# A decoder layer on one core: late pad blocks, first exponentials ahead of the first weights, the last mixture on VectorE, whole weight blocks, and a new order in GpSimd's step

## The chip, the cores and the metric

One core of one Trainium2 chip runs the whole layer as one program. The metric is device time in microseconds (us) of one execution; the kernel before has a median of 726.94 us over three runs (722.2 to 727.7). The engines are TensorE (PE, with its weight loads PEld), VectorE (DVE), ScalarE (ACT), GpSimd (POOL) and SyncE (SP, which only issues DMAs here).

## What is computed

Sixteen tiles of 128 tokens with 256 features go through a layer of three parts: linear and windowed self-attention mixed by a gate, cross-attention over a context, and a mixture of 32 experts (4 chosen per token) with a shared expert. After each part the sum with its input is normalised.

```python
h = layernorm(x, ln_g, ln_b)
lin_out = linear_attention(h)            # elu + 1 features
win_out = window_attention(h, rel_bias)  # 65 offsets, 16 heads
gate = sigmoid(relu(concat(lin_out, win_out, h) @ wg1 + bg1) @ wg2 + bg2)
a = (gate * lin_out + (1 - gate) * win_out) @ wo + bo + x
x1 = layernorm(x + a)
x2 = layernorm(x1 + cross_attention(x1, ctx))
scores = sigmoid(x2 @ router.T)          # 2 of 4 groups by score + bias, then 4 experts
routed = sum(w[t, e] * down[e] @ (silu(gate[e] @ x2[t]) * (up[e] @ x2[t])) for e in topk(t))
out = layernorm(x2 + routed + shared_expert(x2))
```

## The kernel before

Every engine has its own instruction stream, written out by hand as a loop over steps `i`; in step `i` each helper works on tile `i - lag`. Semaphores order the engines. Nothing is scheduled by a planner: what stands first in a stream runs first, and what waits holds up everything behind it on that engine. Float32 values are split into a high and a low float16 part, so most products are three matmuls (high by high, high by low, low by high).

**Stage one, self-attention (0 to 269 us).** At its end the last tile (15) goes through a chain: ACT's tanh gate `gt_`, then on POOL `ma` (gate times difference), `mb` and `mhi` (plus the sum, in both precisions) and `mlo` (low part), then PE's `out_proj`, DVE's `yt_` and `st2` (statistics), POOL's `pow2` (reciprocal root) and `x1` (normalise). Beside it the first two or three tiles of stage two are prepared ("front": x1, projections of q, k, v). A barrier of all engines ends the stage; the first instructions of the next start at 271.18 us.

**Stage two, cross-attention and routing (271 to 538 us).** ACT takes the exponentials (`exps`, four groups of four heads a tile), DVE the minima and low parts, PE the products, POOL low parts, powers and scatters. Routing runs on DVE once per pair of tiles. Beside it the weights of the 32 experts are loaded, two blocks of 128 x 768 a step (`expert(n, 0)`, `expert(n, 1)` on SP, into the tile `east`), split on ACT (`we_high`, line 1425) and POOL (`we_low`, line 1355) into the float16 tiles `we_hi` and `we_lo`. SP loads a block into its buffer only when `we_low` of the block before in that buffer is done. The split goes by pieces: three of 256 columns for k = 0, one of 256 and one of 512 for k = 1, so that the parts lie in five tensors. The host arranges the weights by these pieces. SP also loads the context of tile n (`context`, tile `cst`, shown as front<-in_ctx_t) behind the block of the same step; the first one to be loaded here is tile 2. Its high part is made by ACT (`c_high`), its low part by POOL (`c_low`, line 1344), and PE's `k_proj` and `v_proj` wait for the latter. POOL's step begins with three scatters of token rows to the experts' rows in DRAM (line 1384; the fourth stands at the step's end), then `we_low`, `pow_` (lines 1368 and 1370, for which DVE's `x2` at line 1597 waits), `c_low`, `we_low`, low parts.

**Stage three, experts (538 to 680 us).** 95 tiles of 128 rows: 32 by expert, then 63 by a table. SP gathers a tile's rows from DRAM (line 2035, hT<-x_rows), 15 tiles ahead; PE transposes (line 2258), multiplies by gate and up (2209, or 2240 by table) and down (2269); POOL scatters the result (2051). Rows that no token fills are written beforehand by pad blocks of 128 rows, one per expert, copied by SP in `pad_rows` (register load 1297, DMA 1301): 16 before the gathers begin, 8 ahead of the ninth gather and 8 ahead of the sixteenth. A semaphore for each group of eight experts is waited for ahead of the gathers 0, 8, 16 and 24. The gathers as a whole wait until every scatter of stage two has landed.

**Stage four (680 to 724 us)** adds each token's four results and normalises. The change does not touch it.

## Time and profile before

| | us |
|---|---|
| median of the three runs | 726.94 |
| the profiled execution, from launch to end | 725.46 |
| its span, first to last instruction | 723.7 |
| busy in it: PE, DVE, ACT, POOL | 607.6, 540.5, 534.7, 517.3 |

A row of a timeline gives the start, the duration, the engine, the line of the kernel, the operation, what is written and read, the shape, how many instructions were merged (x4), and in brackets how long the engine stood idle before it and what ended that. "front" is one memory region that holds many small tiles, so context, x1 and others all carry that name; lines tell them apart.

### The profile page before, as it was taken

What the parts mean: (1) busy time and instruction counts of PE and PEld (TensorE: products, weight loads), DVE (VectorE), ACT (ScalarE), POOL (GpSimd) and SP (SyncE); (2) the same over time, 40 slices, a digit from 0 to 9 for tenths busy, and PEclk for the clock granted to TensorE, in tenths of its full rate; (3) what the DMA queues carried; (4) which work ended last, traced back from release to release, by engine and by line L of the source; (5) the groups of instructions that cost most, each with busy time, mean ns of one, the idle gap of its engine ahead of it and who ended that gap; (6) DMA issues with size and microseconds to landing.
All of it is one profiled execution on the core that took longest, in us unless ns stands there. A gap on an engine that the chain in (4) does not pass through costs nothing. (4 is left out here: it accounts for less than half of the span.)

```text
span 723.7 us, 23948 instructions
## 1 busy us (share of the span) xinstructions
PE 607.6 (84%) x7764; PEld 518.6 (72%) x7764; DVE 540.5 (75%) x2070; ACT 534.7 (74%) x1555; POOL 517.3 (71%) x666
## 2 busy tenths in 40 slices
PE   1899999999999757887787788797868999999394
PEld 1678898898788646676666566676758898898272
DVE  2988998898888434778898898867864777676374
ACT  3789999999999537997898997966425776777122
POOL 4767899999999863564788788656642777677574
PEclk9999999999999775998999998968988999999788
DMA  8320000001000003133344544523477656663394
GB/s 295 106 54 2 3 3 3 2 17 53 3 3 2 3 1 108 54 104 106 119 137 149 153 133 138 185 82 102 134 212 198 194 143 213 186 196 111 100 330 163
DMA packets 53640, 77.77 MB, mean 107 GB/s; under 512 B 8456, under 2 KB 42512, under 8 KB 52880
## 3 DMA queue, kind: packets, MB, share of 16 engines
q1 hardware_dynamic: 42768, 56.50, 26.5%
q0 software_dynamic: 7632, 16.87, 6.6%
q10 hardware_dynamic: 3120, 2.88, 1.2%
q8 instruction: 65, 1.06, 0.6%
q14 instruction: 55, 0.45, 0.2%
HBM read 48.62 MB, written 27.49 MB: 105 GB/s over the span
## 5 line engine op out<-in xcount | busy, mean ns | idle before, releaser
L2051 POOL DMA_INDIRECT y_rows<-front,ix x95 | 93.6, 986 | 50.9 <-DVE ix L2155 25.6
L557 ACT ACTIVATE sc<-sc,mn 128x128 f32<-128x128 f32 x256 | 82.6, 416 | 2.4 <-DVE mn L768 2.4
L2076 ACT ACTIVATE gT<-bank 128x512 f16<-128x512 f16 x95 | 56.4, 595 | 32.2 <-DVE eh_lo L2159 22.3
L1384 POOL DMA_INDIRECT x_rows<-rows,slot_ix x64 | 64.5, 1008 | 21.7 <-issue 17.3
L1451 ACT ACTIVATE scx<-bank,mnx 128x128 f32<-128x128 f32 x256 | 74.7, 450 | 4.5 <-DVE mnx L1542 4.4
L1355 POOL TENSOR_TENSOR we_lo<-east,we_hi 128x256 f16<-128x256 f32 (+1 forms) x80 | 59.4, 768 | 10.2 <-ACT we_hi L1425 10.0
L768 DVE CUSTOM_DVE_ANT_0 sc<-bank,rel 128x128 f32<-128x128 f32 x256 | 57.6, 286 | 0.8 <-issue 0.5
L1548 DVE TENSOR_TENSOR pTx_lo<-bank,pTx_hi 128x512 f16<-128x512 f32 x64 | 43.6, 682 | 13.2 <-ACT pTx_hi L1459 13.2
L1815 PE MATMUL bank<-ident,scx 128*128 128x128 f32 x256 | 46.6, 314 | 5.5 <-ACT scx L1451 4.8
L777 DVE TENSOR_TENSOR pT_lo<-bank,pT_hi 128x512 f16<-128x512 f32 x64 | 43.2, 676 | 5.2 <-ACT pT_hi L564 5.0
L1459 ACT ACTIVATE pTx_hi<-bank 128x512 f16<-128x512 f32 x64 | 41.9, 659 | 5.1 <-PE bank L1815 5.1
L2151 DVE COPY front<-bank 128x256 f32<-128x256 f32 x63 | 26.8, 425 | 22.8 <-PE bank L2269 21.6
L1542 DVE TENSOR_REDUCE mnx<-bank 128x4 f32<-128x512 f32 x64 | 41.9, 670 | 2.0 <-PE bank L1805 1.6
L960 PE MATMUL bank<-hT,w_hi 128*128 128x128 f16 x384 | 41.9, 223 | 1.2 <-POOL hT L367 0.9
L2258 PE MATMUL bank<-ident,hT 128*128 128x128 f16 x380 | 37.3, 221 | 6.0 <-DMA hT<-x_rows 6.0
L564 ACT ACTIVATE pT_hi<-bank 128x512 f16<-128x512 f32 x64 | 38.5, 603 | 4.5 <-PE bank L919 4.2
L919 PE MATMUL bank<-ident,sc 128*128 128x128 f32 x256 | 39.4, 277 | 1.1 <-DVE k_lo L758 1.1
L2240 PE MATMUL bank<-we_hi,gT 128*128 x252 | 37.8, 273 | 1.5 <-ACT gT L2076 1.2
L1815 PEld LDWEIGHTS bank<-ident,scx 128*128 128x128 f32 x256 | 31.6, 159 | 8.1 <-ACT scx L1451 7.7
L1425 ACT ACTIVATE we_hi<-east 128x256 f16<-128x256 f32 (+1 forms) x80 | 34.2, 548 | 2.8 <-DMA east<-in_experts 2.8
L1805 PE MATMUL bank<-front 32*128 32x256 f16 x384 | 29.2, 295 | 8.0 <-PEq L1132 5.4
L1361 POOL TENSOR_TENSOR aox<-ao,aox 128x256 f16<-128x256 f32 x16 | 10.7, 668 | 34.9 <-ACT aox L1465 34.9
(309 smaller groups left out, 2443.9 us busy)
## 6 DMA issues: line engine op xcount, KB each, us to landing
east<-in_experts SPq DMA_DIRECT2D x32, 384.0 KB, 3.5
hT<-x_rows SPq DMA_DIRECT2D x95, 129.0 KB, 2.2
rows<-xhl SPq DMA_DIRECT2D x16, 512.0 KB, 4.6
hT<-y_rows SPq DMA_DIRECT2D x16, 512.0 KB, 5.2
x_rows<-pad_block SPq DMA_DIRECT2D x32, 129.0 KB, 2.7
wst<-in_wcat SPq DMA_DIRECT2D x8, 256.0 KB, 7.0
front<-in_ctx_t SPq DMA_DIRECT2D x16, 128.0 KB, 3.4
out<-fin ACTq DMA_DIRECT2D x16, 128.0 KB, 5.0
```

The costliest lines, as they stand in the source:

```text
L557: done = act.activation(sc[:, g, j], sc[:, g, j], ACT.Exp, bias=mn[:, n % 2, g, j:j + 1], scale=-1.0)
L768: dve.tensor_tensor_reduce(out=sc[:, g, j], in0=sc_bank[g][:, j * P:(j + 1) * P], in1=rel[:, g, j], scale=-1.0, scalar=-NEG, op0=ALU.add, ...
L777: dve.tensor_tensor(pT_lo[:, g % 2], pT_bank[g][:].rearrange("p (h k) -> p h k", h=GH), pT_hi[:, g % 2], ALU.subtract).then_inc(pT_rd[g], 1)
L960: last = pe.matmul(room[u][:, m * P:(m + 1) * P], w[:, k, col + m * P:col + (m + 1) * P], hT[:, n, hp, k], start=t == 0 and not bias, stop ...
L1355: pool.tensor_tensor(pair(shared.we_lo, piece, n), arrived(piece), pair(shared.we_hi, piece, n), ALU.subtract).then_inc(we_lo_done[k], 1)
L1384: pool.indirect_dma_start(shared.x_rows, bass.IndirectOffsetOnAxis(ap=slot_ix[:, n, k:k + 1], axis=0), rows4[:, q, k], None).then_inc(shar ...
L1451: done = act.activation(scx[:, g, j], sc_bank[g][:, j * P:(j + 1) * P], ACT.Exp, bias=mnx[:, n % 2, g, j:j + 1], scale=-1.0)
L1459: act.activation(pTx_hi[:, g % 2], pT_bank[g][:].rearrange("p (h k) -> p h k", h=GH), ACT.Copy).then_inc(xpThi_r[g], 1)
L1548: dve.tensor_tensor(pTx_lo[:, g % 2], pT_bank[g][:].rearrange("p (h k) -> p h k", h=GH), pTx_hi[:, g % 2], ALU.subtract).then_inc(xpT_rd[g ...
L1815: last = pe.transpose(pT_bank[g][:, j * P:(j + 1) * P], scx[:, g, j], ident[:])
L2051: pool.indirect_dma_start(c.y_rows, bass.IndirectOffsetOnAxis(ap=ix[:, n % IX], axis=0), yo[:, n % YO], None, bounds_check=NDEST - 1, oob_ ...
L2076: act.activation(gT[:, n % U], GT_BANK[n % len(GT_BANK)], ACT.Copy).then_inc(gt_r, 1)
```

## The change

- **Weights by whole blocks.** `we_high` and `we_low` split a block of 768 columns in one instruction each instead of three (or two); `we_hi` and `we_lo` are one tensor each, 768 columns per expert, and the host leaves the weights in that order. PE takes its operands by `gate_up` and `down` from the new place, with the same matmuls.
- **First exponentials.** The first block's `we_high` moves on ACT from ahead of the first exponentials to behind all sixteen of them, and its `we_low` on POOL to the end of that step. SP loads the context of tile 2 ahead of the first block.
- **Last mixture.** For tile 15 `ma`, `mb`, `mhi`, `mlo` and `x1` run on DVE instead of POOL. Two low parts of the front (`xk_low(1)`, `x1_low(2)`) move on DVE from ahead of the last `yt_` and `st2` to behind them.
- **GpSimd's step.** After two of the scatters come `c_low` and `pow_`, then the third scatter and the weights' low parts.
- **Late paddings.** 20 pad blocks before the gathers, none ahead of the ninth, 12 ahead of the sixteenth.
- PE waits for the last low part of the weights ahead of stage three.

```diff
-PIECES = ((0, 1, 2), (3, 4))
-LATE_PADS = {8: (16, 24), 15: (24, 32)}
+EARLY_PADS = 20
...
@@ DVE, stage one
                         if i == NB + 6:
+                            last_ma(NB - 1)
+                            last_mb(NB - 1)
+                            last_mhi(NB - 1)
+                            last_mlo(NB - 1)
                             xv_low(1)
                             xq_low(1)
+                        if i == NB + 7:
                             xk_low(1)
                             x1_low(2)
+                            last_x1(NB - 1)
...
+                    def last_mb(n):
+                        s = n % 2
+                        dve.wait_ge(mixa, n + 1)
+                        dve.wait_ge(lsum_r, n + 1)
+                        wait(dve, mixlo_r, n - 1)
+                        dve.tensor_tensor(mix[:, s], gt[:, s], lsum[:, s], ALU.add).then_inc(mixb, 1)
...
@@ SP, stage two
                 def expert(n, k):
                     if live(n):
-                        wait(sp, we_lo_done[k], len(PIECES[k]) * n)
+                        wait(sp, we_lo_done[k], n)
                         sp.dma_start(east[:, k], experts[:, n, k]).then_inc(we_in[k], 16)
...
+                context(FRONT)
                 for i in range(NB + 7):
                     expert(i - 2, 0)
                     spread_rows(i - 7)
                     expert(i - 4, 1)
-                    context(i)
-                pad_rows(sp, mybir.EngineType.SP, 0, 16)
+                    if i > FRONT:
+                        context(i)
+                pad_rows(sp, mybir.EngineType.SP, 0, EARLY_PADS)
...
@@ POOL, stage two
                 def we_low(n, k):
                     if live(n):
-                        for j, piece in enumerate(PIECES[k]):
-                            pool.wait_ge(we_hi_done[k], len(PIECES[k]) * n + j + 1)
-                            pool.tensor_tensor(pair(shared.we_lo, piece, n), arrived(piece), pair(shared.we_hi, piece, n), ALU.subtract
-                                               ).then_inc(we_lo_done[k], 1)
+                        pool.wait_ge(we_hi_done[k], n + 1)
+                        pool.tensor_tensor(of_expert(shared.we_lo, n, k), east[:, k], of_expert(shared.we_hi, n, k), ALU.subtract).then_inc(we_lo_done[k], 1)
...
                     scatter(i - 10, 1)
                     scatter(i - 10, 2)
+                    c_low(i - 3)
+                    pow_(i - 6)
                     scatter(i - 10, 3)
-                    we_low(i - 4, 0)
-                    pow_(i - 6)
-                    c_low(i - 3)
+                    if i > 4:
+                        we_low(i - 4, 0)
                     we_low(i - 6, 1)
                     xhl_low(i - 6)
                     x1_low(i)
                     ao_low(i - 5)
                     scatter(i - 9, 0)
+                    if i == 4:
+                        we_low(0, 0)
...
@@ ACT, stage two
                     xv_high(i - 4)
-                    we_high(i - 4, 0)
+                    if i > 4:
+                        we_high(i - 4, 0)
...
                     exps(i - 4, 3)
+                    if i == 4:
+                        we_high(0, 0)
...
@@ SP, stage three
         for n in range(NT):
-            if n in LATE_PADS:
-                pad_rows(*LATE_PADS[n])
+            if n == G:
+                pad_rows(EARLY_PADS, NE)
...
@@ expert weights as PE reads them
-    E = (c.we_hi, c.we_lo)
+    def gate_up(part, e, k):
+        return (c.we_hi, c.we_lo)[part][:, bass.ds(e, EW)].rearrange("p (m k w) -> p m k w", m=3, k=KT)[:, 0:2, k]
```

On POOL, one step in the middle of stage two stands as follows in the kernel before (aox: low part of the attention's output; x_rows: the scatters; we_lo: weights; xvar and xrstd: the power; front<-front: the context's low part; xhl and front<-xs: low parts):

```order
L1361 TENSOR_TENSOR aox<-ao,aox 128x256
L1384 DMA x_rows<-rows,slot_ix 69760x258 x4
L1355 TENSOR_TENSOR we_lo<-east,we_hi 128x256 x3
L1368 TENSOR_SCALAR xvar<-xmv 128x1
L1370 TENSOR_TENSOR xrstd<-xvar,neghalf 128x1
L1344 TENSOR_TENSOR front<-front 128x256
L1355 TENSOR_TENSOR we_lo<-east,we_hi 128x256
L1355 TENSOR_TENSOR we_lo<-east,we_hi 128x2x256
L1375 TENSOR_TENSOR xhl<-xs,xhl 128x256
L1349 TENSOR_TENSOR front<-xs,front 128x256
```

And the same step on POOL in the changed kernel:

```order
L1392 TENSOR_TENSOR aox<-ao,aox 128x256
L1415 DMA x_rows<-rows,slot_ix 69760x258 x3
L1377 TENSOR_TENSOR front<-front 128x256
L1399 TENSOR_SCALAR xvar<-xmv 128x1
L1401 TENSOR_TENSOR xrstd<-xvar,neghalf 128x1
L1415 DMA x_rows<-rows,slot_ix 69760x258
L1387 TENSOR_TENSOR we_lo<-east,we_hi 128x768 x2
L1406 TENSOR_TENSOR xhl<-xs,xhl 128x256
L1382 TENSOR_TENSOR front<-xs,front 128x256
```

The context's low part and the power moved ahead of the last scatter and of all weights; the five pieces became two blocks that stand together.

On ACT, stage two begins like this before (we_hi<-east: a block's high part; scx: exponentials; pTx_hi: high part of the transposed weights; front<-front: the context's high part):

```order
L1413 ACTIVATE front<-xs 128x256
L1425 ACTIVATE we_hi<-east 128x256 x3
L1413 ACTIVATE front<-xs 128x256
L1408 ACTIVATE front<-front 128x256
L1451 ACTIVATE scx<-bank,mnx 128x128 x12
L1459 ACTIVATE pTx_hi<-bank 128x512 x2
L1451 ACTIVATE scx<-bank,mnx 128x128 x4
L1419 ACTIVATE front<-bank 128x512
L1438 ACTIVATE front<-bank 128x256
L1459 ACTIVATE pTx_hi<-bank 128x512
L1425 ACTIVATE we_hi<-east 128x256 x3
```

And on ACT in the changed kernel:

```order
L1447 ACTIVATE front<-xs 128x256 x2
L1442 ACTIVATE front<-front 128x256
L1484 ACTIVATE scx<-bank,mnx 128x128 x12
L1492 ACTIVATE pTx_hi<-bank 128x512 x2
L1484 ACTIVATE scx<-bank,mnx 128x128 x4
L1458 ACTIVATE we_hi<-east 128x768
L1453 ACTIVATE front<-bank 128x512
L1471 ACTIVATE front<-bank 128x256
L1492 ACTIVATE pTx_hi<-bank 128x512
L1458 ACTIVATE we_hi<-east 128x768
```

The first block's high part moved behind the sixteen exponentials; only three short instructions now separate it from the second block's.

On DVE, stage one ends like this in the changed kernel (gt, mix, mix_hi, mix_lo: the last mixture; front: low parts of the front; yt and mv: sum and statistics of tile 15; xs: its normalised result):

```order
L827 TENSOR_TENSOR gt<-gt,ldif 128x256
L834 TENSOR_TENSOR mix<-gt,lsum 128x256
L848 TENSOR_TENSOR mix_hi<-gt,lsum 128x256
L841 TENSOR_TENSOR mix_lo<-mix,mix_hi 128x256
L877 TENSOR_TENSOR front<-bank,front 128x16x16
L865 SCALAR_TENSOR_TENSOR front<-bank,front 128x256
L811 SCALAR_TENSOR_TENSOR yt<-xs,bank 128x256
L818 BN_STATS stats<-yt 128x6
L821 BN_AGGR mv<-stats 128x2
L871 SCALAR_TENSOR_TENSOR front<-bank,par,front 128x2x128 x2
L857 TENSOR_TENSOR front<-xs,front 128x256
L853 TENSOR_SCALAR xs<-yt,mv,rstd 128x256
```

Before, the first four and the last of these stood on POOL, and the rows of lines 871 and 857 stood ahead of that of line 811.

## Rows read from the trace of the kernel before

**Rows 1.** Busy time by stretch: us, PE, PEld, DVE, ACT, POOL, clock, DMA, GB/s

```profile
300.00:331.00 31.00, 24.28 (x357) 19.37 (x356) 24.18 (x71) 30.59 (x95) 18.63 (x30) 1.00 0.33 95
...
380.40:408.00 27.60, 21.92 (x298) 17.89 (x298) 25.04 (x80) 24.23 (x76) 22.34 (x31) 0.94 0.47 145
```

**Rows 2.** Timeline of DVE in a steady step: normalising stage two's result

```profile
409.24 0.54 DVE L1597 TENSOR_SCALAR xs<-bank,xmv,xrstd 128x256 f32<-128x256 f32 x1 [1.25 <-POOL xrstd L1370]
```

**Rows 3.** Timeline of PE: transposes of the tiles 8, 15 and 16

```profile
551.92 0.38 PE L2258 MATMUL bank<-ident,hT 128*128 128x128 f16 x4 [2.00 <-DMA hT<-x_rows]
...
563.59 0.38 PE L2258 MATMUL bank<-ident,hT 128*128 128x128 f16 x4 [1.32 <-DMA hT<-x_rows]
...
564.80 0.39 PE L2258 MATMUL bank<-ident,hT 128*128 128x128 f16 x4
```

**Rows 4.** Timeline of POOL at the end of stage one, tile 15

```profile
261.63 0.73 POOL L383 TENSOR_TENSOR gt<-gt,ldif 128x256 f32<-128x256 f32 x1 [1.22 <-ACT gt L601]
...
263.91 0.96 POOL L421 TENSOR_TENSOR mix_lo<-mix,mix_hi 128x256 f16<-128x256 f32 x1
...
268.15 1.23 POOL L457 TENSOR_SCALAR xs<-yt,mv,rstd 128x256 f32<-128x256 f32 x1
```

**Rows 5.** Timeline of DVE there, a low part of the front

```profile
263.93 0.41 DVE L826 TENSOR_TENSOR front<-xs,front 128x256 f16<-128x256 f32 x1
```

**Rows 6.** A line's durations, ns min/median/max: DVE's sum of two group maxima

```profile
L1614 DVE TENSOR_TENSOR gsum<-g x8: 174/536/589, 323.2 to 516.0; 128x8 f32<-128x8 f32 x8
```

**Rows 7.** Timeline of SP's queue, first weight block

```profile
271.18 0.33 SPq L1315 DMA_DIRECT2D east<-in_experts  x1
```

**Rows 8.** Timeline of ACT at the start of stage two

```profile
275.99 3.18 ACT L1451 ACTIVATE scx<-bank,mnx 128x128 f32<-128x128 f32 x12
...
280.56 1.14 ACT L1451 ACTIVATE scx<-bank,mnx 128x128 f32<-128x128 f32 x4
...
285.69 3.20 ACT L1451 ACTIVATE scx<-bank,mnx 128x128 f32<-128x128 f32 x12
```

**Rows 9.** The tile east: landing of its 32 loads

```profile
DMA to landing us min/median/max: 3.2/3.5/5.1
```

**Rows 10.** Groups by form, 284 to 460 us: busy us, mean ns, idle before

```profile
L1425 ACT ACTIVATE we_hi<-east 128x256 f16<-128x256 f32 x52 | 21.5, 525 | 0.0
...
L1425 ACT ACTIVATE we_hi<-east 128x512 f16<-128x512 f32 x13 | 9.5, 729 | 0.0
...
L1355 POOL TENSOR_TENSOR we_lo<-east,we_hi 128x256 f16<-128x256 f32 x51 | 33.0, 671 | 7.6 <-ACT we_hi L1425 7.4
...
L1355 POOL TENSOR_TENSOR we_lo<-east,we_hi 128x512 f16<-128x512 f32 x12 | 13.8, 1151 | 0.0
```

**Rows 11.** Timeline of POOL in a steady step: power and context's low part

```profile
408.25 0.23 POOL L1368 TENSOR_SCALAR xvar<-xmv 128x1 f32<-128x1 f32 x1
...
409.11 0.66 POOL L1344 TENSOR_TENSOR front<-front 128x256 f16<-128x256 f32 x1
```

**Rows 12.** Timeline of POOL: one scatter of results

```profile
563.17 0.98 POOL L2051 DMA_INDIRECT y_rows<-front,ix  x1 [0.30 <-issue]
```

**Rows 13.** Timeline of PE in the step of rows 2: first product of k_proj

```profile
409.92 0.58 PE L1759 MATMUL bank<-front,w_hi 128*128 128x128 f16 x4 [1.95 <-POOL front L1344]
```

**Rows 14.** The power, line 1370: who waited for it (us, times)

```profile
  DVE xs L1597: 6.8, 6
```

**Rows 15.** Timeline of SP's queue: pads and gathers

```profile
522.83 11.43 SPq L1301 DMA_DIRECT2D x_rows<-pad_block  x16
538.56 3.66 SPq L2035 DMA_DIRECT2D hT<-x_rows  x8
543.03 6.14 SPq L1301 DMA_DIRECT2D x_rows<-pad_block  x8
...
559.67 2.50 SPq L2035 DMA_DIRECT2D hT<-x_rows  x5
```

**Rows 16.** Timeline of ACT in a steady step: high part of a first block

```profile
401.07 1.15 ACT L1425 ACTIVATE we_hi<-east 128x256 f16<-128x256 f32 x3
```

More of the change, by code:

```diff
@@ L1283, in cross_attention, with of_expert @@
         layer = expert_layer(nc, c, st, consts, out)
[L1285 to L1292 removed]
+        def of_expert(part, n, k):
+            return part[:, (2 * n + k) * EW:(2 * n + k + 1) * EW]
         def pad_rows(eng, kind, first, end):
@@ L1423, in we_high @@
                         act.wait_ge(we_in[k], 16 * (n + 1))
-                        for piece in PIECES[k]:
-                            act.activation(pair(shared.we_hi, piece, n), arrived(piece), ACT.Copy).then_inc(we_hi_done[k], 1)
+                        act.activation(of_expert(shared.we_hi, n, k), east[:, k], ACT.Copy).then_inc(we_hi_done[k], 1)
                 def xk_high(n):
@@ L1916, in _ @@
                 pe.wait_ge(xpv_rd, NB)
+                for k in range(2):
+                    pe.wait_ge(we_lo_done[k], NB)
                 layer.on_tensor(pe, lambda bank: bank is room["SD"] and pe.wait_ge(emptied["SD"], NCH))
@@ L2212, in products @@
             return done
-        owners = [e * EI for e in range(NE)]
+        owners = [e * EW for e in range(NE)]
         def tile(i, s, h):
@@ L2268, in tile @@
                 for t, (x_, y_) in enumerate(((0, 0), (1, 0), (0, 1))):
[L2269 removed]
+                    done = pe.matmul(DN_BANK[n % 2][:, 0:D].rearrange("p (h w) -> p h w", h=2), H[x_][:, n % U], down(y_, e),
                                      start=t == 0, stop=t == 2)
```

56 lines of the change are left out of this document (35 added, 21 removed).

## The prediction, made before the changed kernel had run

> **What bounds the kernel now.** The page's line of slices splits the span into stages. For each place that the change touches I then read three views: the busy time of a stretch, to see which engine has no room; the timelines, for who stands idle and for whom; and SP's queue, for when loads leave. Three facts carry the forecast.
>
> Early in stage two ACT is the bound: between 300 and 331 us it is busy 30.59 of 31.00 us [rows 1]. From 353 us on the steps repeat in pairs of 27.60 us, four times, and DVE is the fullest with 25.04 us [rows 1]. Of its 2.56 us of rest, 1.25 is one wait for POOL's power [rows 2]; the rest is mostly the short gaps between instructions that depend on each other. ACT (24.23) and POOL (22.34) have more room. So a wait taken from DVE shortens a pair, one taken from ACT alone does not. In stage three PE is the bound, 1.21 us from one tile to the next (564.80 less 563.59), but it has two holes at the start, 2.00 and 1.32 us, both ended by a gather [rows 3].
>
> **Part 1, the last mixture.** Now POOL's four operations run from 261.63 to 264.87 (263.91 plus 0.96), 3.24 us, and after PE, statistics and power the normalising ends the stage at 269.38 (268.15 plus 1.23) [rows 4]. A DVE operation of this shape takes 0.41 us [rows 5]; four, three of which wait for an earlier one, are about 1.8, a gain of 1.4. Two things take from it. In that gap POOL now does tile 14's `x1`, 1.23 us by the same row [rows 4], while DVE wants two SBUF inputs; a DVE operation of that kind is stretched from 0.174 to a median of 0.536 us where POOL works [rows 6]. One block of up to 1.0 leaves 0.4. And the two low parts that now stand behind the last statistics (three operations of about 0.41 on DVE [rows 5], then PE's transposes and ACT's copy of that tile, together about 2.4 us) replace power and `x1` (2.3 us) as the stage's last work, so the faster `x1` gains nothing. Gain 0.4 to 1.4; I take **-0.8**.
>
> **Part 2, the start of stage two.** Counted from the stage's first instruction at 271.18 [rows 7], ACT now begins the exponentials at +4.81, behind the first weights, and the next tile's at +14.51 (285.69) [rows 8]. Without the block ahead the exponentials need only the context, which is loaded first: +3.2 for the shortest landing of a load [rows 9], about +3.5 with its copy, 1.3 earlier. The sixteen exponentials with the copies between them take 5.71 us (275.99 to 281.70, 280.56 plus 1.14) [rows 8], to +9.2. Now comes the first block: ACT 0.9 and POOL 1.6 us (worked out in part 3), to +11.7. Only then may SP load the second block into that buffer, which lands 3.2 to 3.5 later [rows 9], at +15. ACT's stream has that block's high part ahead of the next context, the last transposed group and the next tile's exponentials: with 0.9 for it and about 1.0 for these, the exponentials start near +16.9 instead of +14.51. So the exponentials that were freed first are paid back, with interest, by a wait for the second block: +2.4 by this row, +1.6 if the pieces overlap as they do now. I take **+2.0**. PE and DVE wait for ACT here, so nothing covers it.
>
> **Part 3, whole blocks.** Pieces of 256 and 512 columns take 0.525 and 0.729 us on ACT, 0.671 and 1.151 on POOL [rows 10]; 256 more columns cost 0.20 and 0.48. A block of 768 should take 0.93 on ACT and 1.63 on POOL. A tile's two blocks now cost ACT 31.0 us over 13 tiles, 2.38, and will cost 1.87: at most 0.5 us less, and about 0.2 if one counts that ACT overlaps the pieces. Where ACT is the bound (290 to 331, nearly four tiles) I take 0.25 a tile, **-1.0**; later it is not the bound and I take nothing. POOL saves 0.6 a tile by durations (4 x 0.671 + 1.151 is 3.84, against 3.26), which it has no need of.
>
> **Part 4, GpSimd's step.** In an odd step POOL begins the power at 408.25 without having been idle, so its input was already there [rows 11]; ahead of it stood a scatter and three pieces of weights. Their removal, about 1.3 (a scatter with its issue, as the results' in [rows 12]) and 2.0 us (3 x 0.671, [rows 10]), less the context's 0.66 [rows 11], brings the power some 2.6 us forward, more than the 1.25 that DVE waits [rows 2]. The context's low part comes about 4 us forward, more than the 1.95 that PE's `k_proj` waits [rows 13]; ACT and DVE wait behind PE there, so this frees ACT too. In the even steps DVE does not wait and there is nothing to win; POOL itself will wait for the statistics, with a scatter behind it that has a whole step to spare. Over the stage DVE's wait is 6.8 us in six places [rows 14]; five are in the paired steps, 6.3 us.
>
> Against that: a block holds POOL for 1.63 us where a piece held it 0.67, and DVE's operations with two SBUF inputs stand until POOL's instruction ends, as the 0.174 that became 0.536 shows [rows 6]. A pair of tiles has four blocks. If DVE meets every one and waits half of it instead of half of a piece, that is 4 x 0.5 us, 2.0 a pair; if it meets none, the present stretching (0.36 in this one line) goes. I take one meeting in five: 0.4 a pair. Five pairs of 1.25 less 0.4 make **-4.3**, with bounds of -7.9 (1.25 plus 0.33 a pair) and +3.8 (1.25 less 2.0).
>
> The Trainium skill's page "SBUF — State Buffer", section "Who interferes with whom", says that VectorE and GpSimd share one port pair as an exclusive lock held for a whole instruction, and that a VectorE instruction with two SBUF inputs contends with GpSimd's reads. The trace agrees with the blocking (0.536 against 0.174). Taken to the letter it speaks for the upper end of that cost, and by it the sum would be up to 8 us higher.
>
> **Part 5, the late pads.** Now SP issues eight gathers from 538.56, 0.46 us apart, then eight pads in 6.14 us, 0.77 each, and the ninth gather only at 549.28 or so; PE stands 2.00 us for it [rows 3, 15]. Without those pads the ninth leaves at 542.3 and has landed long before, so PE goes on at 549.92 instead of 551.92. Seven more tiles at 1.21 bring it to the sixteenth at 558.4; now it got there at 562.27 and stood 1.32 more [rows 3]. For SP the fifteen gathers end at 545.5, twelve pads with their register load need 0.8 and 12 x 0.77, and the sixteenth gather leaves at 555.5 instead of 559.67 [rows 15]; with the 3.8 it takes to reach PE now it is there at 559.4. PE's sixteenth tile then starts 4.2 us earlier than 563.59. If the gather were in time, 5.2; if it landed later or PE kept the pace of now, 2.5. I take **-4.1**. The four more early pads cost nothing as long as the scatters cover them: sixteen took 11.43, 0.71 each, so twenty end at 537.1 and SP waits until 538.56 anyway [rows 15]. If that cover were gone, each pad is 0.7 on the path. POOL's scatter of results, 1.28 us a tile [rows 12], is slower than PE's 1.21 and falls behind by 0.07 a tile, 1.6 over the 23 tiles by expert that are left; eight output buffers hold that.
>
> The other edits are taken as nothing: PE has the same matmuls from another address, and its new wait is for weights that were ready long before.
>
> **Sum.** -0.8 + 2.0 - 1.0 - 4.3 - 4.1 = -8.2 us. Against the profiled execution's 725.46 that is **717.3 us**, 1.1% less; that execution lies 1.5 below the median of the three runs (726.94), against which it is 1.3% less. About 1%, 7.3 us, is what a measurement of this kernel can tell from no change.
>
> **Rivals.**
> *The blocks take back what the new order gives.* DVE meets POOL's longer instructions in every pair, part 4 is +1 instead of -4.3: 722.6 us. For it: DVE has hardly any gaps, so something of it is always due. Against it: the scatters, now between power and weights, read no tile that DVE wants.
> *The weights' load becomes ACT's wait, slower.* SP loads the next block when the low part before it is done, now by 408.25 [rows 11], and ACT wants it half a pair after 401.07, at 414.9 [rows 16]: 6.6 us, 3.1 more than the median landing [rows 9]. In the new order the low part ends 1.2 us later (0.66 + 0.86 ahead, less 0.3 of the merger), in even steps also later by POOL's wait for the statistics, perhaps 1, and a shorter pair takes 0.4 more. That leaves 0.5 to 1.5 us, so from a landing of about 4.5 us on ACT stands in every step with the exponentials behind it. At 1.2 us, twice what the longest landing of 5.1 gives, in each of 13 steps and with part 4's gain lost, the sum is -3.9 + 15.6: 737 us. Against it: ACT has no idle time ahead of the blocks from 284 to 460 us [rows 10], and the median landing is 3.5.
> *The late pads only move the hole.* The sixteenth gather lands behind twelve pads as late as 563: part 5 is -0.5, the time 720.9. Against it: 0.77 a pad is read from this queue.
>
> **How the numbers follow.** The forecast holds 0.60, the blocks 0.20, the late hole 0.08, the load 0.12. The forecast's own range is 711.5 to 721: all parts at their good ends are -14, at their moderate bad ends -4.5. The blocks' rival reaches 724.5. Between 711.5 and 724.5 lies four fifths; left out are the load's rival and what goes still better. Three quarters of the forecast (0.45) ends more than 1% below 725; the rest of it, the blocks and the late hole are within 1% (0.43); slower is the load (0.12).
>
> **What would show it.** Part 1: DVE's `yt_` of tile 15 near 265 and the next stage's first instruction near 270.4. Part 2: the first exponentials 3.5 us after that, and ACT idle some 3 us for the second block. Part 3: blocks near 0.9 and 1.6 us. Part 4: no wait of DVE for the power in the odd steps, pairs of 26.7 us; PE no longer waiting for the context. Part 5: no hole at tile 8, one under 1.5 us at tile 15. ACT waiting for east in the steady steps would make it wrong, and so would pairs of 27.6 us.

## The result and the profile after

The changed kernel is slower: 749.12 us median against 725.2 for the kernel before, ratio 1.032 (95% interval 1.029 to 1.036). One of its ten runs, 756.15 us, fell in a slower state and is left out of the ratio. The prediction was 717.3. The profiled execution took 743.45 us, 18.0 more than that of before, and its span is 741.6 instead of 723.7.

| stretch | before, us | after, us | difference | predicted |
|---|---|---|---|---|
| up to stage two's first instruction | 271.18 | 268.61 | -2.6 | -0.8 (part 1) |
| from there to the power of tile 3 | 66.8 | 68.5 | +1.7 | +1.0 (parts 2, 3) |
| power of tile 3 to power of tile 15 | 169.4 | 189.4 | **+20.0** | -4.3 (part 4) |
| from there to the first gather | 31.2 | 33.5 | +2.3 | 0 |
| first gather to the end | 185.1 | 181.6 | -3.5 | -4.1 (part 5) |

Four of the five lines are within 2.4 us of the forecast. The +2.3 of the fourth lies on the way to the last scatter: DVE's second `wpick` took 2.38 us (at 528.04) where it took 1.27 before (508.93), and the last scatter landed after 5.21 us instead of 3.90. The loss is in the repeating steps of stage two. One pair of steps took 27.60 us before [rows 1]; one of the changed kernel takes 32.26 (columns as in [rows 1]):

```profile
368.54:400.80 32.26, 26.06 (x302) 20.66 (x298) 27.99 (x81) 24.03 (x70) 21.52 (x25) 0.76 0.40 124
```

DVE is busy 2.95 us longer for the same 80 or so instructions, and PE's granted clock (1.00 is 2.4 GHz, 0.50 is 1.2 GHz) is 0.76 on average instead of 0.94. The timeline of DVE in that pair (the sum of two group maxima, stage two's normalising, the places from PE's counts, the statistics):

```profile
383.14 3.78 DVE L1650 TENSOR_TENSOR gsum<-g 128x8 f32<-128x8 f32 x1
...
387.24 0.54 DVE L1633 TENSOR_SCALAR xs<-bank,xmv,xrstd 128x256 f32<-128x256 f32 x1
...
397.34 0.23 DVE L1698 TENSOR_TENSOR slots<-bank,count 128x64 f32<-128x64 f32 x1 [1.24 <-PE bank L1904]
...
399.75 0.43 DVE L1624 BATCH_NORM_STATS2 xstats<-bank 128x6 f32<-128x256 f32 x1 [1.10 <-PE bank L1795]
```

POOL at the same time, and at the next power:

```profile
381.76 0.57 POOL L1401 TENSOR_TENSOR xrstd<-xvar,neghalf 128x1 f32<-128x1 f32 x1
382.52 1.09 POOL L1415 DMA_INDIRECT x_rows<-rows,slot_ix  x1 [0.19 <-issue]
383.64 3.24 POOL L1387 TENSOR_TENSOR we_lo<-east,we_hi 128x768 f16<-128x768 f32 x2
...
400.49 0.22 POOL L1399 TENSOR_SCALAR xvar<-xmv 128x1 f32<-128x1 f32 x1 [3.83 <-DVE xmv L1627]
```

The sum of 128x8, 0.17 us by itself, began at 383.14, beside a scatter and half a microsecond ahead of POOL's blocks, and ended at 386.92, just behind the second block (383.64 plus 3.24 is 386.88). This happened in four of the eight pairs, 3.61 to 3.79 us each time; in the others the sum took 0.17 to 0.83. The power that DVE wanted was there since 382.33, but the normalising stood behind the sum until 387.24. PE and ACT wait for it:

```profile
387.84 0.40 PE L1795 MATMUL bank<-front,w_hi 128*128 128x128 f16 x4 [3.09 <-DVE xs L1633]
...
393.40 0.61 PE L1803 MATMUL bank<-ident,aox 128*128 128x128 f16 x4
```

```profile
387.82 0.42 ACT L1511 ACTIVATE xhl<-xs 128x256 f16<-128x256 f32 x1 [3.46 <-DVE xs L1633]
...
397.43 0.20 ACT L1522 ACTIVATE rt_e<-bank 128x32 f32<-128x32 f32 x1 [2.49 <-PE bank L1893]
```

Then the clock, in two stretches of that pair:

```profile
380.40:388.40 8.00, 4.25 (x74) 3.66 (x69) 7.79 (x20) 4.54 (x15) 6.00 (x8) 1.00 0.33 102
388.40:402.40 14.00, 13.07 (x124) 9.58 (x121) 11.17 (x44) 10.15 (x29) 7.09 (x10) 0.54 0.31 95
```

After a stretch in which PE was busy 4.25 of 8.00 us, the clock is at its lower level (0.5, 1.2 GHz) for most of 14 us in which PE is hardly idle (13.07 busy): four transposes take 0.61 us (0.39 at the full clock, in the kernel before at 379.22), and DVE and ACT wait for PE 1.24, 1.10 and 2.49 us where the counts, the projection and the router's products are late. Not every pair looks like this: the two low stretches that begin between 410 and 450 us last 3 us each. In the kernel before the low stretch of this pair was 3 us, right behind PE's wait of 1.96 for the context (the next pair's is in [rows 13]):

```profile
382.31 0.59 PE L1759 MATMUL bank<-front,w_hi 128*128 128x128 f16 x4 [1.96 <-POOL front L1344]
```

```profile
382.40:383.40 1.00, 1.00 (x11) 1.00 (x11) 1.00 (x3) 0.71 (x2) 1.00 (x2) 0.50 0.82 320
...
385.40:386.40 1.00, 1.00 (x24) 0.98 (x22) 1.00 (x3) 1.00 (x4) 0.00 (x0) 0.99 0.78 283
```

The Trainium skill's page "TensorE: Matmul & The Clock Gate", section "Part 1: The HAM clock gate", says that the throttled state is the default and that activity releases it. The trace agrees for the fall, which came behind little activity in both kernels; for the release it agrees in the kernel before, while in the changed kernel 13.07 us of work in 14.00 did not yet bring the full clock back.

### The profile page after: what moved, and what is told of

It is laid out like the page before. It is cut to its first block and busy times, and to the rows that moved or that the text cites. A ratio compares the mean times of both kernels' runs of the same rounds, so it can differ in the third digit from the quotient of the medians.

```text
span 741.6 us, 23851 instructions
## 1 busy us (share of the span) xinstructions
PE 620.1 (84%) x7764; PEld 526.6 (71%) x7764; DVE 561.5 (76%) x2075; ACT 531.7 (72%) x1507; POOL 506.8 (68%) x613
## 5 line engine op out<-in xcount | busy, mean ns | idle before, releaser
L1387 POOL TENSOR_TENSOR we_lo<-east,we_hi 128x768 f16<-128x768 f32 x32 | 52.1, 1649 | 11.4 <-ACT we_hi L1458 11.0
L1584 DVE TENSOR_TENSOR pTx_lo<-bank,pTx_hi 128x512 f16<-128x512 f32 x64 | 43.6, 682 | 15.1 <-ACT pTx_hi L1492 15.0
L1851 PE MATMUL bank<-ident,scx 128*128 128x128 f32 x256 | 49.2, 328 | 1.7 <-ACT scx L1484 1.6
L1492 ACT ACTIVATE pTx_hi<-bank 128x512 f16<-128x512 f32 x64 | 40.4, 634 | 4.6 <-PE bank L1851 4.6
L1841 PE MATMUL bank<-front 32*128 32x256 f16 x384 | 33.0, 321 | 12.0 <-DVE front L1592 6.1
L1399 POOL TENSOR_SCALAR xvar<-xmv 128x1 f32<-128x1 f32 x16 | 3.6, 223 | 48.5 <-DVE xmv L1627 48.5
L1841 PEld LDWEIGHTS bank<-front 32*128 32x128 f16 x384 | 19.2, 107 | 23.8 <-issue 20.4
L1851 PEld LDWEIGHTS bank<-ident,scx 128*128 128x128 f32 x256 | 33.8, 168 | 2.9 <-ACT scx L1484 2.7
```

The lines of the kernel that those rows point to most:

```text
L1387: pool.tensor_tensor(of_expert(shared.we_lo, n, k), east[:, k], of_expert(shared.we_hi, n, k), ALU.subtract).then_inc(we_lo_done[k], 1)
L1584: dve.tensor_tensor(pTx_lo[:, g % 2], pT_bank[g][:].rearrange("p (h k) -> p h k", h=GH), pTx_hi[:, g % 2], ALU.subtract).then_inc(xpT_rd[g ...
L1841: done = pe.matmul(sc_bank[j][:, m * 2 * P:(m + 1) * 2 * P], qq[r, s, m], kk[r, s, m].rearrange("p b t -> p (b t)"), start=t == 0, stop=t ...
L1851: last = pe.transpose(pT_bank[g][:, j * P:(j + 1) * P], scx[:, g, j], ident[:])
```

## The experiments

Times are medians; a ratio is to the kernel before on the same chip, with its 95% interval. The kernel before took 724.1 to 726.5 us on the chips of the runs, so between chips medians are compared only to some 2 us. "Three pairs" is the time from the power of tile 5 to that of tile 11, and DVE's busy time and PE's granted clock in that stretch. "Pieces" and "blocks" say how POOL makes the weights' low parts, as before or as in the change; "old" and "new order" mean POOL's step. A number alone ("as 3") is an experiment's, and "context early" or "power early" is one of the two moves of the new order.

| kernel | us | ratio | three pairs | DVE | clock |
|---|---|---|---|---|---|
| before | 725.2 | | 82.81 | 74.63 | 0.92 |
| after | 749.1 | 1.032 (1.029 to 1.036) | 95.37 | 85.34 | 0.79 |
| 1 pieces, new order | 741.7 | 1.027 (1.021 to 1.034) | 94.52 | 82.31 | 0.75 |
| 2 blocks, old order | 723.6 | 0.999 (0.996 to 1.002) | 81.19 | 76.53 | 0.94 |
| 3 pieces, old order | 719.6 | 0.993 (0.990 to 0.996) | 82.50 | 75.37 | 0.94 |
| 4 after, sum by reduction | 739.4 | 1.021 (1.018 to 1.024) | 91.17 | 77.96 | 0.79 |
| 5 as 3, context early | 734.7 | 1.011 (1.005 to 1.016) | 91.19 | 76.38 | 0.76 |
| 6 as 3, power early | 736.5 | 1.016 (1.011 to 1.021) | 90.00 | 85.96 | 0.85 |
| 7 as 1, low parts first | 766.1 | 1.058 (1.050 to 1.066) | 102.55 | 75.30 | 0.73 |
| 8 as 1, three reductions | 736.6 | 1.015 (1.011 to 1.020) | 92.72 | 80.17 | 0.74 |
| 9 after, PE filled | 747.2 | 1.032 (1.024 to 1.039) | 98.63 | 86.80 | 0.79 |
| 10 as 5, PE filled | 732.3 | 1.011 (1.003 to 1.018) | 89.21 | 78.28 | 0.86 |
| 11 as 3, three reductions | 719.6 | 0.993 (0.991 to 0.996) | 82.54 | 73.75 | 0.92 |
| 12 as 2, three reductions | 714.8 | 0.986 (0.979 to 0.992) | 79.97 | 72.98 | 0.91 |
| 13 as 5, PE paced | 725.5 | 1.000 (0.998 to 1.002) | 85.48 | 76.25 | 0.86 |
| 14 as 3, first exponentials undone | 719.7 | 0.992 (0.989 to 0.994) | 81.09 | 73.97 | 0.94 |
| 15 as 12, first exponentials undone | 715.0 | 0.986 (0.984 to 0.989) | 80.40 | 73.39 | 0.89 |

**1. Pieces on GpSimd, new order.**

```diff
+PIECES = (((0, 256), (256, 512), (512, 768)), ((0, 256), (256, 768)))
...
-                        pool.tensor_tensor(of_expert(shared.we_lo, n, k), east[:, k], of_expert(shared.we_hi, n, k), ALU.subtract).then_inc(we_lo_done[k], 1)
+                        for a, b in PIECES[k]:
+                            pool.tensor_tensor(of_expert(shared.we_lo, n, k)[:, a:b], east[:, k, a:b], of_expert(shared.we_hi, n, k)[:, a:b], ALU.subtract
+                                               ).then_inc(we_lo_done[k], 1)
```

The waits of SP and PE for these parts count pieces likewise.

> The changed kernel, but GpSimd makes the weights' low parts in pieces again (3 x 256 columns for the first block, 256 and 512 for the second), in the changed kernel's order; ScalarE keeps whole blocks. Theory L (the lock): the loss is VectorE's sum of two group maxima, a 128x8 operation that took 3.78 us in the changed kernel because it stood until two blocks of 1.65 us, back to back, had ended; with pieces of 0.67 it takes at most 1.3, the pairs of steps go from 32.26 us to 27.6 or less, and the time to 716 to 726 us. Theory O (the order): the loss is GpSimd's wait of up to 5.9 us at the power, with all weights and low parts queued behind it; the order is the same here, so pairs stay at 31 us or more and the time at 740 or more.

741.7 us and pairs of 31.5: in theory O's range, far outside L's. The sum hardly stands now (0.41 to 0.44 us in the four pairs, let in when the scatter ends), but the next operations do; the copy of the picks is one (minimum, median, maximum in ns):

```profile
L1653 DVE TENSOR_TENSOR gsum<-g x8: 171/425/490, 322.4 to 532.2; 128x8 f32<-128x8 f32 x8
...
L1662 DVE COPY grep<-gtop x8: 170/1346/3544, 325.3 to 532.7; 128x4 f32<-128x4 f32 x8
```

Shorter instructions alone shorten little of what VectorE stands (DVE is busy 82.31 us in three pairs instead of 85.34): five pieces follow each other without a gap, and the copy of 3544 ns stood until six of POOL's instructions had ended.

**2. Whole blocks, old order.** Scatter, first block, power, context, second block, as before.

```diff
-                    c_low(i - 3)
-                    pow_(i - 6)
                     scatter(i - 10, 3)
                     if i > 4:
                         we_low(i - 4, 0)
+                    pow_(i - 6)
+                    c_low(i - 3)
```

> The changed kernel with whole blocks, but GpSimd's step in the order of before (third scatter, first block, power, context's low part, second block). Theory L: one block at a time can now meet VectorE's sum, with power and context between the two: 0.5 to 1.7 us a pair more than before, pairs of 28 to 29.5 us, time 724 to 735 us. Theory O: everything that GpSimd queued behind the power is back in its place: pairs of 27.6, time 719 to 723.

723.6 us, 25.5 less by the order alone and just above theory O's range. The pairs are 27.06 us (81.19 by three), although DVE is busy 0.6 us longer in each than before: theory L's 28 to 29.5 fails, and in this order blocks cost the pairs nothing. The whole is still 4 us behind kernel 3, and this is lost behind the pairs: from the power of tile 11 to that of tile 15 it takes 59.5 us here and 55.7 there.

**3. Both undone.** The diffs of 1 and 2 together.

> The changed kernel with both undone: pieces on GpSimd and the old order of its step. What is left is the last mixture on VectorE, the first exponentials, ScalarE's whole blocks and the late pads. Both theories: stage two's first instruction at 268.6 us as in the changed kernel (2.6 earlier), stages three and four 3.5 shorter (185.1 to 181.6), pairs of 27.6; 718 to 722 us, against 725 before.

719.6 us, as expected; the order costs 22 us with pieces (741.7 less 719.6) and 25.5 with blocks.

**4. The sum by a reduction**, in the changed kernel.

```diff
-                        dve.tensor_tensor(gsum[:, :, 0:NGRP], g8[:, :, :, 0], g8[:, :, :, 1], ALU.add).then_inc(group_step, 1)
+                        dve.tensor_reduce(gsum[:, :, 0:NGRP], g8[:, :, :, 0:2], AX_X, ALU.add).then_inc(group_step, 1)
```

> The changed kernel with one instruction exchanged: VectorE's sum of two group maxima, an addition of two inputs, is made by a reduction over the same two columns, one input. Theory L: the operation takes 0.2 to 0.3 us instead of 3.78 in the pairs, VectorE's normalising comes some 3 us earlier, PE does not stand 3.09 us there; other two-input operations and the copy behind it may meet the blocks instead, so 727 to 738 us. Theory O: an exchange on VectorE changes nothing, 745 to 752.

739.4 us. One instruction of 128x8, exchanged, gives 9.7 us back, which theory O excludes; theory L's 727 to 738 is just missed too:

```profile
L1650 DVE TENSOR_REDUCE gsum<-g x8: 170/170/171, 321.1 to 529.3; 128x8 f32<-128x16 f32 x8
```

DVE's time in three pairs falls from 85.34 to 77.96, but the three pairs shorten only by 4.2 of the 12.6 us lost (95.37 to 91.17), and the clock stays 0.79. So the held sum is one part, and another is left. (The Trainium skill's page "SBUF — State Buffer", section "Who interferes with whom", says that a reduction never contends with GpSimd on this chip; the trace agrees, 170 to 171 ns in all eight, one of them inside a block of POOL and seven beside a scatter.)

**5 and 6. One of the two moves each**, from kernel 3.

```diff
 # 5: only the context early
+                    c_low(i - 3)
                     scatter(i - 10, 3)
...
-                    c_low(i - 3)
```

```diff
 # 6: only the power early
+                    pow_(i - 6)
                     scatter(i - 10, 3)
...
-                    pow_(i - 6)
```

> The kernel of the third run (pieces on GpSimd, old order) with the context's low part alone moved ahead of the third scatter; the power stays behind the first block's pieces. Theory Q (queue: the loss of the new order is that the weights, which GpSimd did while it waited for the statistics, now stand between the power and the low part that PE's transposes want) and theory L (run: VectorE's two-input operations stand until an unbroken run of GpSimd's operations ends, and the new order puts the longest run right behind the power): both expect no harm, pairs of 26.8 to 27.6 us, 715 to 720 us; PE's wait of 1.95 for the context is gone. If the time is over 730, the context's place is the cause and both theories fall.

> The kernel of the third run with the power alone moved ahead of the third scatter and the weights; the context's low part stays behind the first block. Theories Q and L: this is the move that costs, pairs of 31 to 32.5 us, 735 to 745 us. A time near 720 would say that the two moves only cost together.

734.7 and 736.5 us: each move alone costs 15 to 17 (13 to 17 by the ratios). That 5 costs falls outside both theories. The table shows two different costs. In 6 DVE's busy time rises by 10.6 us in three pairs and the clock is 0.85. Its selection `wpick`, 0.42 us at its shortest, takes 3.44 here, beside a run of POOL:

```profile
368.99 3.44 DVE L1721 TENSOR_TENSOR wpick<-ykey,y 128x256 f32<-128x256 f32 x1
```

```profile
367.25 1.92 POOL L1389 TENSOR_TENSOR we_lo<-east,we_hi 128x256 f16<-128x256 f32 x3
369.13 0.66 POOL L1378 TENSOR_TENSOR front<-front 128x256 f16<-128x256 f32 x1
369.75 1.77 POOL L1389 TENSOR_TENSOR we_lo<-east,we_hi 128x256 f16<-128x256 f32 x2
371.49 0.66 POOL L1409 TENSOR_TENSOR xhl<-xs,xhl 128x256 f16<-128x256 f32 x1
372.12 0.84 POOL L1383 TENSOR_TENSOR front<-xs,front 128x256 f16<-128x256 f32 x1
```

In 5 DVE's busy time rises by 1.0 us only, but the clock is 0.76, and DVE stands for PE as it did in the changed kernel:

```profile
394.02 0.23 DVE L1701 TENSOR_TENSOR slots<-bank,count 128x64 f32<-128x64 f32 x1 [1.12 <-PE bank L1907]
...
396.44 0.43 DVE L1627 BATCH_NORM_STATS2 xstats<-bank 128x6 f32<-128x256 f32 x1 [0.98 <-PE bank L1798]
```

**7. Low parts ahead of the weights**, from kernel 1.

```diff
+                    xhl_low(i - 6)
+                    x1_low(i)
                     if i > 4:
                         we_low(i - 4, 0)
                     we_low(i - 6, 1)
-                    xhl_low(i - 6)
-                    x1_low(i)
```

> The kernel of the first run (pieces, new order) with the low parts xhl and x1 ahead of the weights instead of behind them. Theory Q: PE no longer waits for xhl (1.48 us in the first run), most of the 22 us of the order come back, 719 to 728 us. Theory L: the weights run as long as before, only later, and still meet one of VectorE's two-input operations in each step: 733 to 745 us.

766.1 us, the slowest: POOL's `xhl` waits for ACT's, which waits for the normalising, and everything that POOL has to do stands behind that wait. DVE's busy time is near that of before (75.30), the clock lowest (0.73). Both theories fall on this run: DVE's operations are held no longer than before the change, and the time is the longest of all.

**8, 11, 12. Three reductions**: the sum of 4, and the copies of the picks and of the choice.

```diff
-                        dve.tensor_copy(grep[:, :, 0:2], gtop[:, :, 0:2]).then_inc(pick_step, 1)
+                        dve.tensor_reduce(grep[:, :, 0:2], gtop[:, :, 0:2].unsqueeze(3), AX_X, ALU.add).then_inc(pick_step, 1)
...
-                        dve.tensor_copy(crep[:, :, 0:TOPK], ctop[:, :, 0:TOPK]).then_inc(mask_step, 1)
+                        dve.tensor_reduce(crep[:, :, 0:TOPK], ctop[:, :, 0:TOPK].unsqueeze(3), AX_X, ALU.add).then_inc(mask_step, 1)
```

> The kernel of the first run (pieces, new order) with three of VectorE's operations exchanged for reductions of one input: the sum of group maxima and the two copies of the picks. Theory L: the copy that stood 1.9 us a pair takes 0.2, VectorE comes to the statistics 1.7 us earlier a pair and PE's clock recovers in part: 728 to 736 us. Theory Q: xhl still stands behind the weights, 738 to 743 us.

> The kernel of the third run (pieces, old order: last mixture, first exponentials and late pads alone) with the sum of group maxima and the two copies of the picks as reductions of one input. Theory L: these three no longer stand for GpSimd, 0.4 to 1.0 us less of VectorE in a pair of 27.5; 714 to 719 us if the clock stays, against 719.6. Theory C: a step moved by half a microsecond can also bring the long stretch of low clock, then 725 to 735 us.

> The kernel of the second run (whole blocks, old order) with the same three reductions. Its pairs were 27.06 us, shorter than before, its sum of maxima 1.09 us on average. Theory L: 0.5 to 1.0 us less a pair, 717 to 722 us against 723.6. Theory C: the same if the clock in the pairs stays at 0.94, 725 to 735 us if it falls.

In the new order (8) they give 5 us back (736.6, between the two theories' ranges): the copy no longer stands, but the operation behind it, `cand`, now does (0.79 us on average, 0.30 in run 1), and `wpick` as before (1.35 and 1.41). In the old order with pieces (11) nothing changes, where 714 to 719 was expected: DVE is busy 1.6 us less in three pairs, and the pairs stay as they are. In the old order with blocks (12) they give 8.7 us, more than theory L expected, and make the fastest kernel, 714.8 us, 1.4% under the kernel before; the three pairs account for 1.2 us of it (81.19 to 79.97), and where the rest comes from was not traced.

**9 and 10. PE filled** with repeated transposes (six times in 9, three times in 10) of the third group, for even tiles.

```diff
-                        for j in range(GH):
-                            last = pe.transpose(pT_bank[g][:, j * P:(j + 1) * P], scx[:, g, j], ident[:])
+                        for _ in range(6 if g == 2 and n % 2 == 0 else 1):
+                            for j in range(GH):
+                                last = pe.transpose(pT_bank[g][:, j * P:(j + 1) * P], scx[:, g, j], ident[:])
```

> The changed kernel, with PE's transposes of the third group of exponentials done six times instead of once for every even tile: the same values written again, in the place where PE stood 3.09 us for VectorE's normalising. Theory C (the clock): in the changed kernel the granted clock falls to 0.50 some 5 us after that stop and stays there for 13 to 15 us of each pair, so that VectorE and ScalarE then wait for PE (1.24, 1.10 and 2.49 us in the pair read); with the stop filled, the clock stays near 0.9, pairs go from 32.26 to 28.5 to 30 us and the time to 730 to 740 us; the 3 us that VectorE's sum stands stay. Theory L alone (only VectorE's held operations cost): no change, 745 to 752 us, or more by PE's extra work.

> The kernel of the fifth run (pieces, old order, context's low part alone early) with the same transposes done three times for even tiles, where PE stood 1.20 us. Theory C: in the fifth run VectorE's operations were no longer than before, yet the granted clock was 0.50 for 13 us of each pair; with the stop filled the clock is above 0.9, pairs go from 30.4 to 26.8 to 27.8 us, the time from 734.7 to 715 to 722 us. If the low clock were only an effect of some other delay: 732 to 738 us.

747.2 and 732.3 us, within 2.4 us of the kernels without the filling, and neither is in theory C's range. In 9 the clock over three pairs is 0.79 as without, so the theory's condition did not come about. In 10 it did in part: the clock rises from 0.76 to 0.86, and the three pairs shorten only by 2.0 us (91.19 to 89.21). That speaks against the mean clock as the whole cost. In the pair read the clock is still at 0.5 when the counts and the projection run; whether that place is what counts, or what the added transposes cost PE, these two runs do not separate, and no filling but transposes was tried.

**13. PE paced**, from kernel 5: one wait more.

```diff
                         wait_turn(pe, "XPK", n)
                         pe.wait_ge(clo_r, n + 1)
+                        wait(pe, xln_rstd, n - 2)
```

> The kernel of the fifth run (pieces, old order, context's low part alone early, 734.7 us) with one wait added on PE: the key projection waits for the power of three tiles before, as it did in effect while the context's low part stood behind that power. Nothing is taken away. Theory C (the clock): PE's pause is again one pause at that place, the granted clock in the pairs is 0.9 or more, pairs go from 30.4 to 27.4 to 27.8 us and the time to 717 to 723 us, so that an added wait makes the kernel faster. If the early low part costs in another way (GpSimd's scatter behind it, its operations), the wait changes nothing or makes it slower: 733 to 740 us.

725.5 us: an added wait takes 9.2 of the 15.1 us back that the early context had cost (7.7 of 13.0 by the ratios, as the chips differ). PE stands at the key projection again:

```profile
382.51 0.38 PE L1798 MATMUL bank<-front,w_hi 128*128 128x128 f16 x4 [1.70 <-POOL xrstd L1404]
```

DVE's busy time is that of kernel 5 (76.25 and 76.38), the clock goes from 0.76 to 0.86 and the three pairs from 91.19 to 85.48. Run 10 has the same mean clock and 89.21, so the mean clock alone does not give the time. Pacing reaches neither the 717 to 723 nor the clock of 0.9 expected; 5.9 us of the early context's cost are left.

**14 and 15. The first exponentials undone**, in kernels 3 and 12.

```diff
-                    if i > 4:
-                        we_high(i - 4, 0)
+                    we_high(i - 4, 0)
...
-                    if i == 4:
-                        we_high(0, 0)
```

The first block's low part and the context's load go back to their places likewise.

> The kernel of the third run (last mixture, first exponentials, ScalarE's whole blocks, late pads; 719.6 us) with the first exponentials undone: the first block's high part ahead of them again on ScalarE, its low part at its old place on GpSimd, the context of tile 2 loaded behind the block. The prediction's part 2 says the edit costs 2.0 us, so 717.6 here; the traces so far show the next tile's exponentials 1.5 us later than before, so 718 to 718.5. If the edit gained what it moved, 721 to 723.

> The kernel of the twelfth run (whole blocks, old order, three reductions; 714.8 us) with the first exponentials undone in the same way. As above: 712.5 to 714.5 us if they cost 0.5 to 2 us; above 716 if they gain, or if the clock falls in the pairs.

719.7 and 715.0 us, both within 0.2 us of the kernels with the edit and outside both expected ranges; the ratios, which allow for the other chip, lie 0.13% apart at most. In the profiled executions the way from stage two's first instruction to the power of tile 15 is 233.1 us in 14 (268.62 to 501.71) and 235.7 in 3 (267.27 to 502.95): 2.6 shorter without the edit, nearly all of it before the power of tile 3, which the medians do not show.

## Why the prediction was wrong, step by step

- **Part 1 (-0.8): right in kind, just beyond its upper bound.** From tile 15's tanh gate to stage two's first instruction it took 10.27 us before (260.93 to 271.20) and 8.81 after, -1.5 where 0.4 to 1.4 was given. The other 1.1 of the line in the table was already there ahead of the gate; its cause is not shown, and runs 3 and 14, with the same stage one, begin stage two 1.35 us apart. DVE's four operations took 1.91 us (260.46 to 262.37), 1.8 predicted; the block of up to 1.0 by POOL was 0.2 (0.66 for the second one).
- **Part 2 (+2.0): the mechanism was right, the size 1.5.** From stage two's first instruction to the power of tile 3, run 14 is 2.5 us shorter than run 3; that the whole kernel pays for the edit is not shown, as their medians are equal. The second block came late as described (ACT waits 3.72 us for it), and the next tile's exponentials start 15.97 us behind the stage's first instruction (284.58 less 268.61), 14.51 before:

```profile
268.61 0.72 ACT L1447 ACTIVATE front<-xs 128x256 f16<-128x256 f32 x2 [1.77 <-PEq L1169]
...
271.31 3.20 ACT L1484 ACTIVATE scx<-bank,mnx 128x128 f32<-128x128 f32 x12
...
282.74 0.84 ACT L1458 ACTIVATE we_hi<-east 128x768 f16<-128x768 f32 x1 [3.72 <-DMA east<-in_experts]
...
284.58 3.19 ACT L1484 ACTIVATE scx<-bank,mnx 128x128 f32<-128x128 f32 x12
```

- **Part 3 (-1.0): durations right, gain missed in the new order.** Blocks take 0.84 on ACT and 1.65 on POOL (0.93 and 1.63 predicted), but from those exponentials to the power of tile 3 it took 52.56 us against 52.30. In kernel 3, where the order is the old one, it is 51.40, -0.9.
- **Part 4 (-4.3): failed, and with it the prediction.** It came out at +20.0. The gain itself came: DVE's wait for the power went from 6.8 us in six places to 0.5 in one. What failed is the cost set against it. "I take one meeting in five: 0.4 a pair": the price of a meeting was read from pieces (0.536 for 0.174, [rows 6]), with at most half of a block each. In the kernel before the sum was let in at the first end of a piece, though the next one followed at once:

```profile
379.55 0.54 DVE L1614 TENSOR_TENSOR gsum<-g 128x8 f32<-128x8 f32 x1
```

```profile
380.00 0.67 POOL L1355 TENSOR_TENSOR we_lo<-east,we_hi 128x256 f16<-128x256 f32 x1
```

  The new order puts both blocks right behind the power and a scatter, where DVE comes with its sum, and there the sum stood past the end of the first block to that of the second, 3.6 us more than by itself, in four of eight pairs. The upper bound of +3.8 was built from half blocks and was too low by five times. "In the even steps [...] there is nothing to win; POOL itself will wait for the statistics, with a scatter behind it that has a whole step to spare" counted the scatter and left out what else stood behind it: both blocks and the low part `xhl`. POOL waited 48.5 us at the power in all (the group's last column; 13.8 before), and began the blocks only behind it:

```profile
L1399 POOL TENSOR_SCALAR xvar<-xmv 128x1 f32<-128x1 f32 x16 | 3.6, 223 | 48.5 <-DVE xmv L1627 48.5
```

  And "more than the 1.95 that PE's `k_proj` waits [...] so this frees ACT too" took PE's wait for a loss. Taking it away cost 15 us by itself (run 5), and a wait put back at that place returned 9 of them (run 13). In the traces PE pauses later without it, and the low clock falls on the counts and projections that DVE waits for.
- **Part 5 (-4.1): right in its path, -3.5, with some luck.** The hole at the ninth tile is gone; the one at the sixteenth is 1.78 instead of 1.32 (under 1.5 was forecast), and from PE's first transposes to those of its sixteenth tile it takes 19.37 us instead of 22.79. Fifteen gathers with the gap behind them took 9.55 us where 6.9 was counted, twelve pads 8.3 where 10 was: two misses that partly cancel. The four more early pads were taken as free; with twenty of them the last scatter landed after 5.21 us instead of 3.90, some 1.3 on the path in the line ahead, and whether the pads are the reason was not tried.

```profile
559.99 8.17 SPq L2078 DMA_DIRECT2D hT<-x_rows  x15
569.54 8.21 SPq L1332 DMA_DIRECT2D x_rows<-pad_block  x12
577.80 21.39 SPq L2078 DMA_DIRECT2D hT<-x_rows  x22
```

```profile
562.22 1.47 PE L2301 MATMUL bank<-ident,hT 128*128 128x128 f16 x12 [4.26 <-DMA hT<-x_rows]
...
581.59 0.38 PE L2301 MATMUL bank<-ident,hT 128*128 128x128 f16 x4 [1.78 <-DMA hT<-x_rows]
```

- **The rivals.** "The blocks take back what the new order gives" named the lock, but priced part 4 at +1; "against it: the scatters, now between power and weights, read no tile that DVE wants" missed what stands behind the scatters, and the scatter itself: in four pairs of run 1 the sum, begun beside one, ended with it (0.41 to 0.44 us instead of 0.17). "The weights' load becomes ACT's wait" was given the right side and the wrong cause: in the pair read ACT never waits for east. "The late pads only move the hole" did not come.

Shown by runs: the order costs 22 to 25.5 us, either move alone 15 to 17 (1 to 3, 5, 6); the held operations are a part of it (4, 8 and DVE's time in 6); a wait of PE gives 9 us of the early context back (13). How the loss divides can be read from the time of DVE, the fullest engine, between the powers of tile 3 and tile 15, in us:

| kernel | stretch | DVE busy | waits for PE | for ACT | for POOL's power |
|---|---|---|---|---|---|
| before | 169.4 | 145.2 | 4.2 | 7.9 | 6.3 |
| after | 189.4 | 163.2 | 13.0 | 8.1 | 0 |
| 3 | 167.1 | 145.3 | 4.1 | 5.1 | 7.2 |
| 5 as 3, context early | 180.3 | 147.3 | 11.2 | 9.9 | 6.9 |
| 6 as 3, power early | 181.5 | 162.4 | 4.6 | 9.2 | 0 |

In the changed kernel DVE is busy 18.0 us longer for the same 478 instructions and waits 8.8 us longer for PE, against 6.3 us less for the power; the held operations are the largest entry. The early power brings the first of these (run 6: 17 us), the early context the second (run 5: 7.1, and 4.8 for ACT). This is an account, not a separation: each run that took one cost away changed the other, and the two moves together lost less than the sum of both. Open are what the last 6 us of kernel 5 are, and at which of POOL's ends a held operation is let in. That the low clock is the means by which PE's pace acts rests on the traces; no run held the clock and changed nothing else, and run 10 raised its mean without the gain.

## What to carry to other kernels

Before work of GpSimd is moved, look at which of VectorE's operations with two SBUF inputs, or copies, will fall into its longest unbroken run, and let the upper bound of the price be the whole run: the same sum took 0.54 us in the kernel before and 3.78 in the changed one. A small sum can be made a reduction instead. An engine's wait is not yet a gain to be had: here PE's place of waiting went with where the clock was low, so a step that takes such a wait away needs the granted clock of the stretches behind it in its sum. Moves within one engine's step are best tried one at a time: here the two moves lost 22 us, and the four edits left in kernel 3 won 4.5.

## What was not expected of the hardware

VectorE's operation could stand through the ends of several of GpSimd's instructions, not of one: in run 6 `wpick` began at 368.99 and ended at 372.43, while the last of three pieces, a low part, two pieces and `xhl` ended one after the other without a gap. The Trainium skill's page "SBUF — State Buffer", section "Who interferes with whom", says that the lock is held for the whole instruction. The trace agrees for the sums of the kernel before, which came in at the first end; in run 6 and in four sums of the changed kernel the wait was longer, and the measurement decides here. It is no rule that the wait lasts for the whole run either: `wpick` of run 6 ended while one more low part ran, the sum of run 1 ended ahead of all pieces, and what decides is not shown. And the same kernel with one wait more (run 13 against run 5) was 9 us faster.
